# Low parts of three transposed blocks on GpSimd, the maximum subtracted on VectorE alone, in a new order of the pipeline

## The edit

In the first attention VectorE now subtracts the maximum in all four banks, and TensorE's matmuls with the negated identity go. For the blocks B, C and D ScalarE first copies the transposed block from PSUM to SBUF (`xt`), takes the high part from that copy, and GpSimd subtracts the two in SBUF; block A stays as it was. The order of the work is new on every engine, the loop begins at another point of the pass, and an item is stored six passes behind its load in place of five. The fill and the drain of the pipeline, outside the loop, are rewritten to match. The loop runs 58 times in place of 59. The bias row, used only at the start, shares the space of `y1f`.

```diff
-DEPTH = 5
+DEPTH = 6
...
+        xt = {s: sb(f"xt_{s}", [P, KC, S]) for s in "BCD"}
...
 # SyncE, the loop
...
-                store_y(t - 5)
...
+                store_y(t - 6)
...
 # VectorE, the loop (whole, as it is after the change)
+                dve.wait_ge(s["M1_mm"], t - 1)
+                key_max(1).then_inc(s["M1_max"], 1)
+                dve.wait_ge(s["ld_x_ln"], 16 * t)
+                moments("A", x_ln, t).then_inc(s["ln_eps_A"], 1)
+                dve.wait_ge(s["v0_mm"], t)
+                values0_out(W[1]).then_inc(s["v0_pad"], 1)
+                dve.wait_ge(s["M0_mm"], t)
+                key_max(0).then_inc(s["M0_max"], 1)
+                moments("C", x2, t - 4).then_inc(s["ln_eps_C"], 1)
+                dve.wait_ge(s["G_tanh"], nth(0, 6, t))
+                gated(0, W[1]).then_inc(s["G_a"], 1)
+                dve.wait_ge(s["G_a"], nth(0, 6, t))
+                hidden(0, W[1]).then_inc(s["G_h"], 1)
+                dve.wait_ge(s["A1_mm"], t)
+                head_max(1).then_inc(s["A1_max"], 1)
+                dve.wait_ge(s["A1_max"], t)
+                subtract_max(1, 0).then_inc(s["A1_sub_dve"], 1)
+                subtract_max(1, 1).then_inc(s["A1_sub_dve"], 1)
+                dve.wait_ge(s["T_hi_A"], t)
+                transposed_lo("A", W[1]).then_inc(s["T_lo_A"], 1)
+                dve.wait_ge(s["T_lo_A"], t)
+                dve.wait_ge(s["A0_z"], t)
+                reciprocal0(W[1], 0).then_inc(s["A0_rz"], 1)
+                dve.wait_ge(s["G_tanh"], nth(1, 6, t))
+                gated(1, W[3]).then_inc(s["G_a"], 1)
+                dve.wait_ge(s["G_a"], nth(1, 6, t))
+                hidden(1, W[3]).then_inc(s["G_h"], 1)
+                dve.wait_ge(s["G_tanh"], nth(2, 6, t))
+                gated(2, W[0]).then_inc(s["G_a"], 1)
+                dve.wait_ge(s["G_a"], nth(2, 6, t))
+                dve.wait_ge(s["G_lo"], nth(0, 6, t))
+                hidden(2, W[0]).then_inc(s["G_h"], 1)
+                normalise(W[1], 0).then_inc(s["A0_p"], 1)
+                dve.wait_ge(s["G_tanh"], nth(3, 6, t))
+                gated(3, W[2]).then_inc(s["G_a"], 1)
+                dve.wait_ge(s["G_a"], nth(3, 6, t))
+                dve.wait_ge(s["G_lo"], nth(1, 6, t))
+                hidden(3, W[2]).then_inc(s["G_h"], 1)
+                dve.wait_ge(s["G_tanh"], nth(4, 6, t))
+                gated(4, W[3]).then_inc(s["G_a"], 1)
+                dve.wait_ge(s["A1_z"], t)
+                reciprocal0(W[1], 1).then_inc(s["A1_rz"], 1)
+                dve.wait_ge(s["G_a"], nth(4, 6, t))
+                dve.wait_ge(s["G_lo"], nth(2, 6, t))
+                hidden(4, W[3]).then_inc(s["G_h"], 1)
+                dve.wait_ge(s["G_tanh"], nth(5, 6, t))
+                gated(5, W[0]).then_inc(s["G_a"], 1)
+                dve.wait_ge(s["yz0_mm"], t)
+                queries_to_rows(0, W[2]).then_inc(s["yz0"], 1)
+                dve.wait_ge(s["G_a"], nth(5, 6, t))
+                dve.wait_ge(s["G_lo"], nth(3, 6, t))
+                hidden(5, W[0]).then_inc(s["G_h"], 1)
+                normalise(W[1], 1).then_inc(s["A1_p"], 1)
+                dve.wait_ge(s["yz1_mm"], t)
+                queries_to_rows(1, W[2]).then_inc(s["yz1"], 1)
+                dve.wait_ge(s["yz1"], t)
+                reciprocal1().then_inc(s["rz1"], 1)
+                dve.wait_ge(s["rz1"], t)
+                weigh().then_inc(s["y_weighed"], 1)
+                dve.wait_ge(s["y_weighed"], t)
+                queries_to_columns().then_inc(s["yC"], 1)
+                dve.wait_ge(s["yA_hi"], t)
+                low(y_lo["A"][:, :, :], two(W[0], KC), y_hi["A"][:, :, :]).then_inc(s["yA_lo"], 1)
+                head_max(0).then_inc(s["A0_max"], 1)
+                dve.wait_ge(s["A0_max"], t)
+                subtract_max(0, 0).then_inc(s["A0_sub_dve"], 1)
+                subtract_max(0, 1).then_inc(s["A0_sub_dve"], 1)
+                dve.wait_ge(s["woC_mm"], t)
+                residual(x3, x2_before, W[3]).then_inc(s["res_C"], 1)
+                dve.wait_ge(s["res_C"], t)
+                moments("D", x3, t - 5).then_inc(s["ln_eps_D"], 1)
+                dve.wait_ge(s["dn_mm"], nth(5, 6, t))
+                dve.wait_ge(s["x2_before"], t)
+                residual(x2, x1, W[2]).then_inc(s["res_B"], 1)
+                dve.wait_ge(s["woA_mm"], t)
+                dve.wait_ge(s["res_B"], t)
+                residual(x1, x_res, W[0]).then_inc(s["res_A"], 1)
+                dve.wait_ge(s["res_A"], t)
+                moments("B", x1, t - 2).then_inc(s["ln_eps_B"], 1)
...
 # VectorE, taken out of its loop
-                transposed_lo("C", W[2]).then_inc(s["T_lo_C"], 1)
...
-                transposed_lo("D", W[2]).then_inc(s["T_lo_D"], 1)
...
-                transposed_lo("B", W[2]).then_inc(s["T_lo_B"], 1)
...
 # GpSimd, the loop
+                add_row(x3_biased, x3, 1)
+                pool.wait_ge(s["T_hi_D"], t)
+                pool.tensor_tensor(xt_lo["D"][:, :, :], xt["D"][:, :, :], xt_hi["D"][:, :, :].bitcast(F32), ALU.subtract)\
+                    .then_inc(s["T_lo_D"], 1)
+                pool.wait_ge(s["T_hi_B"], t)
+                pool.tensor_tensor(xt_lo["B"][:, :, :], xt["B"][:, :, :], xt_hi["B"][:, :, :].bitcast(F32), ALU.subtract)\
+                    .then_inc(s["T_lo_B"], 1)
+                pool.wait_ge(s["ln_eps_A"], t)
+                root("A", t).then_inc(s["ln_rstd_A"], 1)
+                pool.wait_ge(s["f1_out"], t)
+                last_residual(x3_biased).then_inc(s["res_D"], 1)
+                heads_total(0, t - 2).then_inc(s["A0_z"], 1)
+                pool.wait_ge(s["G_hi"], nth(0, 6, t))
+                hidden_lo(0).then_inc(s["G_lo"], 1)
...
+                pool.wait_ge(s["yC_hi"], t)
+                pool.tensor_tensor(y_lo["C"][:, :, :], y1f[:, :, :], y_hi["C"][:, :, :].bitcast(F32), ALU.subtract)\
+                    .then_inc(s["yC_lo"], 1)
+                pool.wait_ge(s["T_hi_C"], t)
+                pool.tensor_tensor(xt_lo["C"][:, :, :], xt["C"][:, :, :], xt_hi["C"][:, :, :].bitcast(F32), ALU.subtract)\
+                    .then_inc(s["T_lo_C"], 1)
+                pool.wait_ge(s["A0_exp"], nth(0, 2, t))
+                add_heads(0, 0)
...
 # ScalarE, the loop
-                transposed_hi("C", W[2]).then_inc(s["T_hi_C"], 1)
...
+                act.wait_ge(s["T_mm_D"], t - 1)
+                act.activation(xt["D"][:, :, :], two(W[0], KC), ACT.Copy).then_inc(s["T_out_D"], 1)
+                act.wait_ge(s["T_out_D"], t)
+                split_hi(xt_hi["D"][:, :, :], xt["D"][:, :, :]).then_inc(s["T_hi_D"], 1)
+                act.wait_ge(s["ln_rstd_B"], t)
+                ln_apply("B", x1).then_inc(s["ln_B"], 1)
+                act.wait_ge(s["T_mm_B"], t)
+                act.activation(xt["B"][:, :, :], two(W[2], KC), ACT.Copy).then_inc(s["T_out_B"], 1)
+                act.wait_ge(s["T_out_B"], t)
+                split_hi(xt_hi["B"][:, :, :], xt["B"][:, :, :]).then_inc(s["T_hi_B"], 1)
+                act.wait_ge(s["f1_mm"], t)
+                act.wait_ge(s["st_out"], 16 * (t - 1))
+                act.activation(y_out[:, :, :], two(W[2], NT), ACT.Copy).then_inc(s["f1_out"], 1)
...
+                act.wait_ge(s["A1_sub_dve"], nth(0, 2, t))
+                exponential(e0, 1, 0).then_inc(s["A1_exp"], 1)
+                act.wait_ge(s["A1_sub_dve"], nth(1, 2, t))
+                exponential(e0, 1, 1).then_inc(s["A1_exp"], 1)
+                act.wait_ge(s["G_mm"], nth(1, 6, t))
+                tanh(1, W[3]).then_inc(s["G_tanh"], 1)
+                act.wait_ge(s["G_mm"], nth(2, 6, t))
+                tanh(2, W[0]).then_inc(s["G_tanh"], 1)
+                act.wait_ge(s["G_h"], nth(1, 6, t))
+                hidden_hi(1).then_inc(s["G_hi"], 1)
+                act.wait_ge(s["T0_mm"], t)
+                exponential(e1, 0, 0).then_inc(s["T0_exp"], 1)
+                act.wait_ge(s["G_h"], nth(2, 6, t))
+                hidden_hi(2).then_inc(s["G_hi"], 1)
+                tanh(3, W[2]).then_inc(s["G_tanh"], 1)
+                exponential(e1, 0, 1).then_inc(s["T0_exp"], 1)
+                act.wait_ge(s["G_mm"], nth(4, 6, t))
+                tanh(4, W[3]).then_inc(s["G_tanh"], 1)
+                act.wait_ge(s["G_a"], nth(3, 6, t))
+                act.wait_ge(s["G_mm"], nth(5, 6, t))
+                tanh(5, W[0]).then_inc(s["G_tanh"], 1)
...
+                act.wait_ge(s["yA1_mm"], t)
+                split_hi(y_hi["A"][:, :, :], two(W[0], KC)).then_inc(s["yA_hi"], 1)
+                act.wait_ge(s["yC"], t)
+                split_hi(y_hi["C"][:, :, :], y1f[:, :, :]).then_inc(s["yC_hi"], 1)
+                act.wait_ge(s["T_mm_C"], t)
+                act.activation(xt["C"][:, :, :], two(W[3], KC), ACT.Copy).then_inc(s["T_out_C"], 1)
+                act.wait_ge(s["T_out_C"], t)
+                split_hi(xt_hi["C"][:, :, :], xt["C"][:, :, :]).then_inc(s["T_hi_C"], 1)
+                act.wait_ge(s["A0_sub_dve"], nth(0, 2, t))
```

(275 more changed lines are left out.)

2318 lines of the change are left out of this document (1148 added, 1170 removed), and 12 rows, old and new, of tables (given, passing).

## The program it belongs to

```python
x = x + jnp.tanh(g_xattn[0]) * _L0_xattn_ref(ctx_1024, ctx_1024, _layernorm(x), ...)  # softmax over the heads
x = x + jnp.tanh(g_ffn[0]) * _L0_ffn_ref(_layernorm(x), ...)                          # silu gate, hidden 768
x = x + jnp.tanh(g_xattn[1]) * _L1_xattn_ref(_layernorm(x), ctx_1024, ...)            # softmax over the 120 keys
x = x + jnp.tanh(g_ffn[1]) * _L1_ffn_ref(_layernorm(x), ...)                          # linear, weight plus low-rank part
```

## Baseline

| | us |
|---|---|
| median of 3 runs | 2559.1 |
| lowest, highest | 2557.95, 2560.62 |
| the profiled execution's own time | 2557.85 |
| its span | 2556.1 |

### Profiler output for the unedited kernel

One profiled execution on the slowest core, in us unless ns is written; L12 is line 12 of the kernel. 1 busy time (PEld: TensorE's weight loads), 2 busy tenths in 40 slices (PEclk: granted clock), 3 DMA queues, 4 the chain that ended last, 5 costly groups with the idle time before them and its releaser, 6 DMA issues.

```text
span 2556.1 us, 70068 instructions
## 1 busy us (share of the span) xinstructions
PE 2461.6 (96%) x27972; PEld 2148.1 (84%) x27972; DVE 2312.3 (90%) x4252; ACT 1614.8 (63%) x3210; POOL 1482.6 (58%) x1808
## 2 busy tenths in 40 slices
PE   6999999999999999999999999999999999999997
PEld 4888888888888888888888888888888888888886
DVE  7889999999999999999999999999999999999974
ACT  4566666666666666666666666666666666666653
POOL 4555565565665665665665665665665665655642
PEclk9999999999999999999999999999999999999999
DMA  2000010010010100110100100110100110110000
GB/s 101 20 26 23 29 31 23 29 31 23 29 31 19 33 31 19 33 31 19 33 31 19 33 31 19 33 31 19 33 31 19 33 31 19 33 31 19 30 18 14
DMA packets 74322, 73.20 MB, mean 29 GB/s; under 512 B 6555, under 2 KB 73393, under 8 KB 74290
## 3 DMA queue, kind: packets, MB, share of 16 engines
q1 hardware_dynamic: 74290, 72.75, 9.0%
HBM read 54.90 MB, written 16.78 MB: 28 GB/s over the span
## 4 chain that ended last, share of the span: by engine, by line
PE 48%; DVE 47%; issue 3%; ACT 1%; POOL 0%; DMA 0%; SPq 0%; POOLq 0%; DVEq 0%; ACTq 0%
PE work L1853 11%; PE work L1854 9%; PE work L1855 9%; DVE m L1287 6%; DVE e L1305 6%; DVE m L1296 5%; PE scores L1956 5%; PE work L1989 5%; DVE x L1324 4%; DVE y_q L1315 3%; PE scores L1946 3%; DVE scores L1293 3%; PE work L1892 2%; DVE work L1301 2%; PE work L1870 2%
## 5 line engine op out<-in xcount | busy, mean ns | idle before, releaser
L738 ACT ACTIVATE e<-scores 120x1024 f32<-120x1024 f32 x512 | 497.3, 1023 | 133.5 <-PE scores L1956 97.2
L1853 PE MATMUL work<-xt_hi_B,w_hi 128*128 128x256 f32 x1536 | 452.5, 295 | 1.9 <-DVE xt_lo_B L1267 0.9
L1855 PE MATMUL work<-xt_hi_B,w_lo 128*128 128x256 f32 x1536 | 432.9, 282 | 0.0
L1854 PE MATMUL work<-xt_lo_B,w_hi 128*128 128x256 f32 x1536 | 432.9, 282 | 0.0
L395 POOL TENSOR_TENSOR h_lo<-h_f,h_hi 128x256 fp32r<-128x256 f32 x384 | 291.8, 773 | 219.6 <-ACT h_hi L688 219.6
L401 POOL TENSOR_TENSOR zt<-e 120x512 f32<-120x512 f32 x256 | 325.4, 1281 | 78.7 <-ACT e L738 78.6
L1853 PEld LDWEIGHTS work<-xt_hi_B,w_hi 128*128 128x128 f32 x1536 | 289.3, 188 | 58.7 <-issue 21.3
L1287 DVE TENSOR_REDUCE m<-scores 120x128 fp32r<-120x2048 f32 x128 | 291.6, 2278 | 3.3 <-PE scores L1946 3.3
L1305 DVE TENSOR_TENSOR e<-e,work 120x2048 f32<-120x2048 f32 x128 | 292.0, 2282 | 2.2
L688 ACT ACTIVATE h_hi<-h_f 128x256 fp32r<-128x256 f32 x384 | 157.1, 432 | 215.8 <-DVE h_f L1281 211.2
L1854 PEld LDWEIGHTS work<-xt_lo_B,w_hi 128*128 128x128 f32 x1536 | 289.2, 188 | 2.8
(11 more groups left out here) (214 smaller groups left out, 7299.4 us busy)
## 6 DMA issues: line engine op xcount, KB each, us to landing
x_res<-xp SPq DMA_DIRECT2D x64, 256.0 KB, 2.8
x_ln<-xp SPq DMA_DIRECT2D x64, 256.0 KB, 2.9
y<-y_out SPq DMA_DIRECT2D x64, 256.0 KB, 2.2
ctx_f_A<-cp SPq DMA_DIRECT2D x64, 128.0 KB, 2.1
ctx_f_C<-cp SPq DMA_DIRECT2D x64, 128.0 KB, 2.0
qm<-mT SPq DMA_DIRECT2D x256, 4.0 KB
e<-wi SPq DMA_DIRECT2D x3, 768.0 KB, 6.1
w_ctx<-wc SPq DMA_DIRECT2D x1, 656.0 KB
```

Source lines behind the costliest of these rows:

```text
L738: return act.activation(e[0:SC, c, 2 * h:2 * h + 2, :, :].rearrange("p a b n -> p (a b n)"), scores[0:SC, 2 * h:2 * h + 2, :].rearrange("p ...
L1853: pe.matmul(out, a_hi, b_hi_, start=first, stop=False, skip_group_check=parts)
L1854: pe.matmul(out, a_hi, b_lo_, start=False, stop=False, skip_group_check=parts)
L1855: last = pe.matmul(out, a_lo, b_hi_, start=False, stop=end, skip_group_check=parts)
```

## Expected

The prediction took the exchange between VectorE and TensorE as the bound: -17 us from shorter passes and about 5 us for fill and drain sum to -12 us, 2547 us, 8 times in 10 between 2500 and 2592.

## On the chip

The edit cost 1.2% of the run time.

The changed kernel takes 2588.31 us (2588.12 to 2588.88) against 2559.35 us before; the ratio is 1.0116, 95% interval 1.0103 to 1.0128. That is 29 us more where 12 us less had been forecast. The profiled execution has a span of 2586.1 us.

The account below looks back on a forecast made before the run.

Parts of the forecast that it names:

- What sets the pace: Steady loop: bound by the exchange between VectorE and TensorE, one pass 38.49 us, VectorE busy 93.2% of the stretch.
- the matmuls that left TensorE: TensorE in the loop: loses two pairs of matmuls, 0.46 us for the pair on the chain, -0.9 us of work.
- The floor of VectorE: VectorE's busy time per pass: rises by 0.36 us, from 35.9 to 36.2 us.
- +2.4 for the subtractions: VectorE, each pass: gains two subtractions of 1.22 us.
- -2.1 for the low parts: VectorE, each pass: loses three low parts of 0.69 us.
- The idle time: VectorE in the new order: idle falls from 2.6 to about 2.0 us, a pass of 38.2 us, -17 us over 58.
- The other side: VectorE's idle stays at 2.6 us, 0.36 us comes on top: +21 us, about 2585 us; slower had chance 0.37.
- the longer chain from transpose to low part: Blocks B, C and D: four steps in place of three, about 1.2 us more, which the greater lag must hide.
- Fill and drain: Outside the loop: one more stage of lag makes fill and drain emptier, costing about 5 us net.

## Afterwards

### Why the prediction was wrong

**The cause of the slowdown.** In the new order the load of `x_ln`, the block that stage A normalises, was issued third behind SyncE's wait for the residual of stage A, so it was issued 1.6 us after that residual ended and took 3.2 us to land, while VectorE, in the new order, was free for it 3.9 us after the residual: it waited 0.98 us in each pass. Being late, it also ran its small negation into GpSimd's new low part of B, and was held there (0.92 us in place of 0.17). With this load put first of the three behind the same wait, and so issued 1.4 us earlier, the kernel took 2502 us against 2588; issued ahead of that wait, with the two other loads in their place, it took 2501, 87 us or 1.50 us a pass less. That is three times the 29 us lost, so the rest of the change, new order included, was a gain of 2.2% on the kernel before.

**What sets the pace: right.** The prediction named VectorE and TensorE as the bound in exchange, and took VectorE's busy time as the floor. With only the two subtractions moved to VectorE, in the old order, the time grew by 144 us, 2.45 us a pass for 2.44 us of work. About 0.26 us of it are longer meetings with GpSimd, so VectorE's work counts nearly whole, and the matmuls that left TensorE (0.9 us a pass by the prediction's count) bought little or nothing.

**The floor of VectorE: size right, two terms missing.** Forecast was 36.2 us busy a pass, from +2.4 for the subtractions and -2.1 for the low parts; measured 36.4. The sum had left out what meeting GpSimd costs VectorE: the negation of the mean for stage A went from 0.45 us to 0.92, while the weighing of the second attention, which had run beside GpSimd's low parts of the hidden layer before, went from 2 x 0.70 to 2 x 0.42. These two nearly cancel. With the load issued earlier the negation is short too, and VectorE is busy 35.8 us.

**The idle time: the step that failed.** The prediction walked the new order through with the durations of the engines and got 2.0 us idle in place of 2.6, and from it a pass of 38.2 us. Measured are 2.45 us idle and 38.81 us a pass, 0.6 us more than forecast, of which 0.45 are idle time. Its walk names no load and no place in SyncE's queue, so every load counted as landed in time. Of the 2.45 us, 0.98 are the wait for `x_ln`. With the load ahead of the residual's wait VectorE is idle 1.47 us and the pass is 37.31 us, 0.9 below the forecast. So on the engines the new order was better than the walk made it; on the one queue that was not walked it was worse. That the forecast lay only 41 us from the result is partly luck, as these two took from each other.

**The other side: right in time, wrong in reason.** The way to a slower end that the prediction gave was idle time that stays at 2.6 us because of the exponentials, tanh and the longer chain from transpose to low part, 2585 us. The time came out at 2588, but none of those three set it: VectorE has no wait on ScalarE left in the loop. TensorE does wait, 0.83 us a pass for the low part of B and up to 0.7 us for an exponential ahead of its scores (weight loads of TensorE, changed kernel):

```profile
PEld work L2135 <- POOL xt_lo_B L576: 8.3, 10, 0.8
PEld scores L2238 <- ACT e L846: 7.6, 11, 0.7
```

With the load of `x_ln` ahead of the residual's wait, and neither the chain nor the exponentials touched, the first is 0.29 us and the second is gone from the list:

```profile
PEld work L2135 <- POOL xt_lo_B L576: 2.9, 10, 0.3
```

So most of the two came with the late load.

**Fill and drain: mis-sized.** The prediction put 5 us on the emptier fill and drain; measured are 11 us (50 us more outside the loop, less the one pass of 38.5 us that left it). It does not depend on the load: with `x_ln` ahead of the residual's wait there are 2498.7 - 58 x 37.31 = 335 us outside the loop, as in the changed kernel.

**VectorE held by GpSimd.** That GpSimd holds VectorE is shown by the changed kernel with the load of `x_ln` issued 1.1 us later still, behind one more load, which took 2590 us: VectorE waited 0.65 us longer for it in each pass, the negation became 0.53 us shorter, and the time moved by only 2 us. In the timelines the negation ends within 0.02 us of the end of GpSimd's operation. By the Trainium skill, page "SBUF — State Buffer", section "SBUF: two separate sides", VectorE and GpSimd share one port pair under a lock that is held for a whole instruction, and a VectorE operation in a two-port mode, or with two SBUF inputs beside a GpSimd operation that reads SBUF, is blocked until it is free. The trace agrees for the weighing, which has two SBUF inputs: 0.42 us alone and a mean of 0.70 beside GpSimd's work. The negation has one such input and took 0.17 us alone and 1.14 us when held; that fits the rule if it ran in a two-port mode, which no trace here shows.

Both ways of issuing the load earlier removed the wait and the hold together, so neither was priced by a run of its own. In the profiles the 1.50 us divide into 0.98 us less idle time and 0.52 us less busy time; in the latter the hold on the negation for A is 0.75 us less, and 0.37 us came back as a hold on that for C. Left open is what the low parts on GpSimd and the new order each gain. The low parts were not moved back alone, so their -2.1 us rest on their durations in the kernel before, 0.69 us each, and the new order was not run with the old division of the work.

### What to carry to other kernels

When the order of a software pipeline is changed, walk the queue that issues the loads as you walk the engines: write down for each load what wait stands ahead of it, even another buffer's, and how long before its first use it is asked for. A load whose buffer has long been free can still stand behind a wait that it does not need: here the load that now waited for the residual could be issued 23 us earlier. A small VectorE operation beside GpSimd's work need not keep its length: the negation of 0.17 us cost 1.14 us when it fell into an operation of GpSimd, and that shows in the profile as busy time, not as a wait.

### Hardware behaviour that was not expected

- A load of 256 KB issued by SyncE in the changed kernel took 0.38 us to issue and a median of 3.2 us to land, and each of the two loads queued ahead of it on SyncE delayed its issue by 0.6 or 0.8 us. On a pass of 38.8 us in which the DMA engines were busy only 8%, the order of three loads alone was worth 3.4% of the time.
- The hold by GpSimd absorbed lateness: with the load issued 3.38 us behind the start of the residual in place of 2.28, the pass grew by 0.02 us (38.83 against 38.81).
- TensorE's granted clock was 0.993 to 0.998 of full speed in every run of all these kernels, though its matmuls were busy 90% of the span in one and 96% in another; it explains none of the differences.
